# Expert tiles placed behind step 18 of the attention-and-FFN pipeline, with the last pieces of attention and routing between the tiles

**Profiler page.** The page is one execution under the profiler, slowest core; times in us unless marked ns, Lnnn a source line. Parts: engine busy times, 40 slices in busy tenths (PEclk is TensorE's granted clock), DMA queues, the critical chain, the costliest instruction groups (busy, mean ns, idle before and its releaser), DMA issues.

```text
span 1332.8 us, 27511 instructions
## 1 busy us (share of the span) xinstructions
PE 1113.1 (84%) x8482; PEld 914.1 (69%) x8482; DVE 734.5 (55%) x1985; ACT 570.2 (43%) x1256; POOL 449.2 (34%) x612
## 2 busy tenths in 40 slices
PE   3889999999988899999999999989772289998870
PEld 2657676666656798888888888888651267776760
DVE  3666667666651654566666666655434354444543
ACT  2254545555543444444445444444331145553330
POOL 4244444444421111233333333352465100005516
PEclk8799999999985899999999999998555589997885
DMA  6444444444420820011111111120222123334535
GB/s 211 126 135 120 134 117 135 114 122 130 117 81 2 277 71 21 21 40 47 41 39 39 42 42 42 43 68 31 89 75 69 61 82 96 99 102 141 151 120 174
DMA packets 99156, 122.17 MB, mean 92 GB/s; under 512 B 16118, under 2 KB 87996, under 8 KB 99068
## 3 DMA queue, kind: packets, MB, share of 16 engines
q1 hardware_dynamic: 92156, 102.17, 25.5%
q0 software_dynamic: 6912, 18.88, 4.4%
HBM read 64.37 MB, written 56.10 MB: 90 GB/s over the span
## 4 chain that ended last, share of the span: by engine, by line
PE 58%; DVE 14%; issue 8%; ACT 8%; POOL 4%; DMA 2%; POOLq 1%; SPq 1%; another core or an unknown queue 1%; DVEq 1%; ACTq 0%
PE bank L888 4%; PE bank L801 3%; PE bank L1504 3%; PE bank L1506 3%; PE bank L1505 3%; DVE a_negm L1216 2%; PE bank L803 2%; PE bank L802 2%; PE bank L600 2%; PE bank L575 2%; PE bank L590 2%; PE bank L615 2%; PE bank L1517 2%; PE bank L592 2%; PE bank L591 2%
## 5 line engine op out<-in xcount | busy, mean ns | idle before, releaser
L1097 ACT ACTIVATE a_prob<-bank 128x512 f32<-128x512 f32 x192 | 114.6, 598 | 138.4 <-PE bank L888 137.6
L1216 DVE TENSOR_REDUCE a_negm<-bank 128x2 f32<-128x512 f32 (+1 forms) x192 | 129.8, 685 | 34.0 <-PE bank L855 34.0
L1504 PE MATMUL bank<-b_xF_hi,wff_hi 128*128 128x256 f32 x512 | 146.4, 286 | 2.2 <-DVE b_xF_lo L1862 1.4
L1505 PE MATMUL bank<-b_xF_lo,wff_hi 128*128 128x256 f32 x512 | 145.8, 285 | 0.0
L1506 PE MATMUL bank<-b_xF_hi,wff_lo 128*128 128x256 f32 x512 | 145.2, 284 | 0.0
L745 POOL DMA_INDIRECT m_ring<-y_sorted,b_k_rows x64 | 62.2, 972 | 225.4 <-DMA y_sorted<-m_y 159.9
L1321 POOL TENSOR_SCALAR_AFFINE_SELECT a_prob<-a_prob 128x1024 f32<-128x1024 f32 x64 | 70.1, 1096 | 174.2 <-ACT a_prob L1097 174.2
L1870 DVE TENSOR_TENSOR b_hf<-bank,b_sg 128x256 f32<-128x256 f32 x128 | 54.1, 423 | 125.1 <-ACT b_sg L1725 122.6
L1725 ACT ACTIVATE b_sg<-bank 128x256 f32<-128x256 f32 x128 | 49.1, 384 | 152.2 <-PE bank L1506 148.8
L888 PE MATMUL bank<-a_Q,a_K 50*128 50x256 f32 (+1 forms) x512 | 109.4, 317 | 1.7 <-DMA a_Q<-bias_rows 1.7
L855 PE MATMUL bank<-a_K,a_Q 48*128 48x256 f32 (+1 forms) x512 | 108.6, 313 | 0.0
(11 more groups left out here) (269 smaller groups left out, 3281.9 us busy)
## 6 DMA issues: line engine op xcount, KB each, us to landing
scr<-a_split SPq DMA_DIRECT2D x64, 256.0 KB, 2.4
a_Q<-scr SPq DMA_DIRECT2D x192, 64.0 KB, 2.2
a_K<-scr SPq DMA_DIRECT2D x192, 64.0 KB, 2.3
m_xs<-x_sorted SPq DMA_DIRECT2D x78, 128.0 KB
y_sorted<-m_y SPq DMA_DIRECT2D x78, 128.0 KB
x_sorted<-b_r_zeros SPq DMA_DIRECT2D x1, 6016.0 KB, 20.0
parts<-b_split SPq DMA_DIRECT2D x16, 256.0 KB
out<-x_res SPq DMA_DIRECT2D x16, 256.0 KB
```

What stands on the lines that cost most here:

```text
L1097: nc.scalar.activation(o, src, ACT.Exp, scale=float(HD) ** -0.5).then_inc(S.exps, 1)
L1216: nc.vector.tensor_reduce(R.negm[:, p, j, c0:c0 + n], ps[bank][:, :].rearrange("p (h k) -> p h k", h=n), axis=AX.X, op=ALU.max, negate=Tru ...
L1504: pe.matmul(o, wh, xh, start=(c == 0), stop=False)
L1505: pe.matmul(o, wh, xl, start=False, stop=False)
```

**Starting point.**

| what | us |
|---|---|
| three runs: median (lowest to highest) | 1331.33 (1325.21 to 1339.67) |
| the profiled execution: its time | 1334.63 |
| its span, first to last instruction | 1332.8 |
| mean granted TensorE clock in it | 0.894 of full |
| TensorE matmul busy | 1113.1 (84%) |
| DVE, ACT, POOL busy | 734.5, 570.2, 449.2 |

**Reference program.**

```python
x = x + attn0(layernorm(x))          # 16 heads, causal, rope
x = x + ffn0(layernorm(x))           # silu(gate) * up, 1024 wide, then down
x = x + attn1(layernorm(x))          # queries grouped on 4 key/value heads
h = layernorm(x)
scores = h @ Wg.T                    # 8 experts
w = softmax over the top 2 scores, scattered to 8 experts
for e in range(8):                   # 176 wide
    x += w[:, e:e+1] * ((silu(h @ W1[e].T) * (h @ W2[e].T)) @ W3[e].T)
```

**Modification.** Phase 2 ends with step 18 instead of 20, and the barrier between phases 2 and 3 is gone: each engine goes from its list of step 18 to its list of the tiles. What steps 19 and 20 did is put behind single tiles: for sequence 15 the output product, residual add, layer norm and all of routing, for sequence 14 routing from the scores on. On PE these pieces stand behind tiles 0, 1, 3, 5, 7, 9 and 11, on DVE behind tiles 0 to 14. Their transposes and scores use bank 7, so the tiles' `down` has bank 6 alone, and waits for the copy `y` of the tile before. The two memsets and group 0's table (`begin`) stand in DVE's list of step 18, ahead of that step's last DVE work; group 1's table moves from behind tile 4 to behind tile 16. POOL scatters sequences 14 and 15 and fills group 1 while the tiles run. The weights come in 12 chunks of 640 columns in steps 16 to 18, ACT's part of them in pieces m = 4 to 7. Separately, in all steps, `pe_down` stands directly behind `pe_up`, ahead of the attention pieces, save at m = 2.

```diff
-WM_CHUNK, WT_CHUNK = WD_MAIN // NSEQ, -(-NEXP * E // NTAIL)
+NMAIN = 12
+WM_CHUNK, WT_CHUNK = WD_MAIN // NMAIN, -(-NEXP * E // NTAIL)
...
 def down(i, at):
     eng.wait_ge(S.hT_lo, i + 1)
-    if i >= 2:
-        eng.wait_ge(S.y, i - 1)
-    o = ps[6 + i % 2][:, 0:E]
+    if i >= 1:
+        eng.wait_ge(S.y, i)
+    o = ps[6][:, 0:E]
...
+def rest(i):                               # PE, called last in each tile
+    if i == 0:
+        layer["pe_oT"](eng, NSEQ - 1)
+    if i == 1:
+        layer["pe_out"](eng, NSEQ - 1)
+    if i == 3:
+        eng.wait_ge(layer["S"].residual, NSEQ)
+        route.pe_scores(eng, NSEQ - 2)
+    if i == 5:
+        route.pe_pos(eng, NSEQ - 2)
+    if i == 7:
+        eng.wait_ge(route.S.chain, (NSEQ - 2) * route.LINKS + 11)
+        route.pe_xT(eng, NSEQ - 1, 1, 7)
+    if i == 9:
+        route.pe_scores(eng, NSEQ - 1)
+    if i == 11:
+        route.pe_pos(eng, NSEQ - 1)
...
 xT(0)
 xT(1)
+eng.wait_ge(route.S.xT_lo, NSEQ - 1)
+eng.wait_ge(wf.lo1, NMAIN)
+eng.wait_ge(wf.tail, 3 * NTAIL)
...
+def rest(i):                               # DVE, called last in each tile
+    if i == 0:
+        layer["v_oT"](eng, NSEQ - 1)
+    if i == 1:
+        layer["v_res"](eng, NSEQ - 1)
+    if i == 2:
+        route.v_ln(eng, NSEQ - 1)
+    if i == 3:
+        route.v_rank(eng, NSEQ - 2)
+    if i == 5:
+        route.v_index(eng, NSEQ - 2, 0)
+    if i == 7:
+        route.v_lo(eng, NSEQ - 1, 7)
+    if i == 8:
+        route.v_weights(eng, NSEQ - 2)
+    if i == 9:
+        route.v_rank(eng, NSEQ - 1)
+    if i == 11:
+        route.v_index(eng, NSEQ - 1, 1)
+    if i == 14:
+        route.v_weights(eng, NSEQ - 1)
+    if i == 16:
+        v_table(eng, LINKED, 1)
...
 def pool(eng):
+    route.p_ln(eng, NSEQ - 1)
+    route.p_scatter(eng, NSEQ - 2, 0)
+    route.p_scatter(eng, NSEQ - 1, 1)
+    route.p_fill(eng, 1)
...
 for m in range(NM):                        # pe_step
     if live(t):
         pe_up(pe, t, p, m)
+    if m < 2:
+        if live(t - 1):
+            pe_down(pe, t - 1, NM - 2 + m)
+    elif m > 2 and live(t):
+        pe_down(pe, t, m - 2)
...
-    if m < 2:
-        if live(t - 1):
-            pe_down(pe, t - 1, NM - 2 + m)
-    elif live(t):
-        pe_down(pe, t, m - 2)
+    if m == 2 and live(t):
+        pe_down(pe, t, 0)
...
-if isinstance(t, int) and NSEQ <= t < NSEQ + 4 and m % 2:
-    act_weights(act, 4 * (t - NSEQ) + m // 2)
+if isinstance(t, int) and NSEQ <= t < NSEQ + 3 and m >= 4:
+    act_weights(act, 4 * (t - NSEQ) + m - 4)
...
+if isinstance(t, int) and t == last and m == 4:      # v_step
+    X1["begin"](dve)
...
-first, end, last = 6, 14, NSEQ + 4
+first, end, last = 6, 14, NSEQ + 2
...
 B1["run"](pe, "pe")                        # the same on all five engines
+X1["pe"](pe)
 end_of_phase(pe, 2)
-X1["pe"](pe)
-end_of_phase(pe, 3)
```

More of the change, by code:

```diff
@@ L311, in routing, with bank_of, positions @@
             NS = NT * NEXP
-            score_ps = ps[4][:, 0:NS]
-            before_ps = ps[4][:, NS:2 * NS].rearrange("p (j e) -> p j e", j=NT)
-            total_ps = ps[4][:, 2 * NS:3 * NS].rearrange("p (j e) -> p j e", j=NT)
+            LATE = NSEQ - 2
+            def bank_of(s):
+                return ps[7 if isinstance(s, int) and s >= LATE else 4]
+            def positions(s):
+                return [bank_of(s)[:, k * NS:(k + 1) * NS].rearrange("p (j e) -> p j e", j=NT) for k in (1, 2)]
             def pe_scores(pe, s):
@@ L359, in pe_pos @@
                 chosen = R.chosen[:, :, :].rearrange("p j e -> p (j e)")
-                pe.matmul(ps[4][:, NS:2 * NS], maskb[:, 0, :], chosen, start=True, stop=True)
-                pe.matmul(ps[4][:, 2 * NS:3 * NS], R.oneb, chosen, start=True, stop=True)\
+                pe.matmul(bank_of(s)[:, NS:2 * NS], maskb[:, 0, :], chosen, start=True, stop=True)
+                pe.matmul(bank_of(s)[:, 2 * NS:3 * NS], R.oneb, chosen, start=True, stop=True)\
                     .then_inc(S.pos_ps, 1)
@@ L442, in routing, with experts @@
             return out
-        def experts(R, route):
+        def experts(R, route, layer):
             S = Names()
@@ L616, in down @@
                         .then_inc(S.down, 1)
+                def rest(i):
[15 more added lines that the diff above has]
+                        route.pe_pos(eng, NSEQ - 1)
                 at = {}
+                eng.wait_ge(layer["S"].h, NSEQ * INTER0 // P)
+                eng.wait_ge(layer["S"].ffres, NSEQ)
+                eng.wait_ge(route.S.chain, (NSEQ - 3) * route.LINKS + 11)
                 eng.wait_ge(S.table, 1)
@@ L636, in pe @@
                         xT(i + 2)
+                    rest(i)
             def act(eng):
@@ L674, in act @@
                         xT(i + 2)
+                    if i == 0:
+                        layer["act_oT"](eng, NSEQ - 1)
+                    if i == 4:
+                        route.act_xn(eng, NSEQ - 1, 1)
+                    if i == 7:
+                        route.act_tanh(eng, NSEQ - 2)
+                        route.act_hi(eng, NSEQ - 1, 7)
+                    if i == 13:
+                        route.act_tanh(eng, NSEQ - 1)
             def dve(eng):
@@ L722, in dve @@
                         xT(i + 2)
-                    if i == 4:
-                        n = v_table(eng, n, 1)
+                    rest(i)
+                    if i == TOKENS[1].tile:
+                        eng.wait_ge(route.S.weights, NSEQ)
                     if i >= TOKENS[1].tile + 6:
@@ L731, in dve, with begin @@
                     add(k)
+            def begin(eng):
+                for k in range(2):
+                    nc.vector.memset(R.h[:, k, :], 0.0).then_inc(S.count, 1)
+                assert v_table(eng, 2, 0) == LINKED
             def pool(eng):
+                route.p_ln(eng, NSEQ - 1)
+                route.p_scatter(eng, NSEQ - 2, 0)
+                route.p_scatter(eng, NSEQ - 1, 1)
+                route.p_fill(eng, 1)
                 first = 0
@@ L749, in pool @@
                     first = end_item[g]
-            return dict(sp=sp, pe=pe, act=act, dve=dve, pool=pool)
+            return dict(sp=sp, pe=pe, act=act, dve=dve, pool=pool, begin=begin)
         def attention(region):
@@ L2092, in p_step @@
                         route.p_fill(pool, g)
-                if isinstance(t, int) and NSEQ <= t < NSEQ + 4:
+                if isinstance(t, int) and NSEQ <= t < NSEQ + 3:
                     for n in range(4):
```

37 lines of the change are left out of this document (18 added, 19 removed).

**After the run.** Run time went down by 3.2%.

| | median of the runs, us | ratio to before, 95% interval |
|---|---|---|
| before (4 runs) | 1332.18 | |
| after (4 runs, 1285.61 to 1293.89) | 1290.52 | 0.9683 (0.962 to 0.9747) |

The kernel is 3.2% faster, 41.7 us between the medians; the forecast was 1287, its range 1270 to 1304. The profiled execution of after took 1285.61 us, with a span of 1283.9 against 1332.8 before.

A forecast was written before the change was run, and what follows sets the result against it. TensorE was taken to set the pace almost everywhere, save a trough at the barrier before the tiles. From 1332.8 us, -10 - 49 + 4.7 + 7 + 2.5 gave 1288.0 span, forecast as a 1287 us median, range 1270 to 1304.

The forecast's parts named there:

- Products of `down` ahead: Live steps: one more `down` fills PE's wait for ACT's exponentials; -10 us, bounds 0 and -15.1.
- The order gives nothing: Rival, live steps: DVE's or ACT's list sets the step and the wait returns at another piece; 1297 us, chance 0.12.
- Start of the tiles: Steps 19 and 20, barrier and table leave the path; first `up` at 1008.1 against 1057.08, -49 us (-53 to -45).
- Pieces between the tiles: Scores, output products, transposes and positions add 42 products of 0.11 us to PE among the tiles; +4.7 us.
- the pieces stop the tiles: Rival: PE waits at several pieces, the clock falls, tiles 0 to 16 take 1.5 us more each; 1313 us, chance 0.07.
- POOL's bursts: Scatters and fills in a row beside tiles stop ACT once, then the clock falls; +7 us, bounds 0 and 14.
- Cheap tiles: Rival: no stop in POOL's bursts and no hold of DVE by POOL; 1276 us, chance 0.18.
- One bank: `down` waits for the previous tile's `y`: free at full rate, 0.35 us some 7 times during gathers; +2.5 us (0 to 8).
- Group 1's table: It still stops PE for 5.04 us, now behind tile 16; no difference.
- the signs named ahead: First `up` about 59 us earlier, exponentials' wait about 0.5, two-input operations held, tile period 2.67, one ACT gap, tail 40 us.

The follow-up runs named there:

- The two cures: Two kernels on the changed one: group 0's table in step 16 with its last part in step 18 (0.966), or step 18's weight pieces issued first on POOL (0.9665).
- the fills spread: Changed kernel with each of group 1's eight fills waiting for a tile, one every two tiles: ratio 0.963 to the kernel before.
- the spread scatters: Kernel of the run with even gathers, plus scatters of sequences 14 and 15 issued one every two tiles: median 1246.77 us, ratio 0.9354.
- the run with the table in the better gap: Changed kernel with group 0's table in step 16, its last part in step 18 ahead of the memsets: ratio 0.966, gap 79.9 us.
- in another row: Changed kernel with group 1's eight fills still in one row but held back until tile 27's `y`: downs 30 and 31 took 5.29 and 5.35 us.
- the two-bank run: Changed kernel with `down` on two banks again from tile 15 on: ratio 0.9694.
- the run with even gathers: Changed kernel with spread fills, early weights, group 0's table in step 16, group 1's in pieces, plus gathers and adds three per two tiles: 1248.34 us, 0.9349.
- the run with the table early: Changed kernel with group 0's table computed in three parts in steps 16 and 17 instead of step 18: ratio 0.9695, gap 84.9 us.
- the run with the weights early: Changed kernel with step 18's four weight pieces put first in POOL's list of that step: ratio 0.9665, gap 80.4 us.

**Why the prediction was right.**

The time was within 4 us and inside the range, but some of that is luck: errors of single terms cancel. By its terms:

- **Products of `down` ahead**, -10: measured -10.5 in the change and -10.4 alone, with the wait's longest at 0.6 where 0.5 was forecast. Right, size and mechanism. "The order gives nothing" is out.
- **Start of the tiles**, -49: measured -47.6 for the gap. The size was right and the step inside it was wrong. The prediction let POOL's run hold "operations with two SBUF inputs" and so had the table ready before POOL ended, and SP's loads beside that run at no cost. In the trace a one-input operation of the table was held, 6.51 us for 0.19, so the loads too stood behind POOL's run and were on the path: 3.0 us lie between the last cast's end and PE's first transpose. The price came out alike because both readings hang on the end of that run (79.7 us behind the last live `up`; 80.0 was forecast) and add some 4 to 5.5 us to it. The two cures show the hold's price: 5.3 us (79.9) and 4.8 us (80.4).
- **Pieces between the tiles**, +4.7: before, downs 0 to 12 took 45.1 with 7.2 of table stall (8.33 and 4.17 instead of twice 2.65), so 37.9 without; after, 42.1, that is +4.2, with scatter 14's short stop in it, and +2.6 in the run where that is spread (40.5). Over-sized by about 2; "the pieces stop the tiles" is out: PE's only wait in them is one of 0.3 us. Its 1.5 us a tile rested on one slow tile behind the stall (`down` 5, 4.17), not on several.
- **POOL's bursts**, +7 for one stop, bounds 0 and 14: the term that was mis-sized. Downs 13 to 15 lost 10.6 (19.1 against 8.5 with the fills spread), and scatter 14 cost 0.8 (by the spread scatters). Of the two parts of the 7, the lower clock was about right (5 forecast, 3.8 found), and the wait was too short: 2.3 of PE for one stop of ACT, where the trace has four stops and 6.9 us of PE. The clock can cost more behind a short stop too: in the run with the table in the better gap downs 0 to 12 took 44.9 us where the other kernels whose scatter 14 is a row took 40.9 to 42.1. The mechanism was right: it is shown by the fills spread, in another row, and the gathers. "Cheap tiles" is out.
- **One bank**, +2.5: 1.2, by the two-bank run. The trace's 1.3 us to spare held. In the gathers, which the prediction charged with all of it, nothing shows, not even where their stops are gone: tiles 51 to 73 of the run with even gathers took 2.6 to 2.8 us each with one bank.
- **Group 1's table**, no difference: 7.2 before, 6.7 after (14.7 against 8.0).

Sum forecast -44.8 of span, found -48.9, of which -4.2 lie in the first phase, whose code is the same. In the rest, -44.7, the bursts cost about 4 us more than forecast, and the pieces, the bank and the table about 4 less; that these meet is luck. Of the signs named ahead, one failed beside the held operation: ACT had four gaps at the fills, not one.

The Trainium skill's page "SBUF — State Buffer", section "SBUF: two separate sides", names for the lock between VectorE and GpSimd not only VectorE operations with two SBUF inputs but also those in a 2-port performance mode; the prediction counted the first kind only. The trace is in keeping with the second kind (L528, one input, held 6.51 us), though no row shows in which mode L528 ran. The section has the lock last "for the whole instruction": here and in the run with the table early DVE was let in behind none of the four instructions of the run, and stood longer than that.

**What to carry to other kernels.**

Work that is moved beside busy engines brings its bursts along: the eight fills, which before had no tile beside them (every engine stood in the barrier), cost 10.6 us as part of a row of twelve beside tiles, 5 as a row of eight, and nothing that shows when each waited for a tile. Where TensorE is the bound, a stop of another engine can be paid twice, as TensorE's wait and as a lower clock behind it (6.9 and 3.8 us here). A wait on a count of finished tiles is a cheap way to space such transfers, for gathers too (17.9 us here, together with fewer additions a tile). Before a table or other chain of small VectorE operations is placed, look where GpSimd runs long operations over SBUF, and keep the two apart; moving the chain to another step helps only if that step has no such run.

**What was not expected of the hardware.**

- ACT stops in rows of indirect DMAs though it uses none of their data: mostly 1 to 5 us at a time, 6.8 at the longest, in rows of six to twelve issued 1.27 us apart. Rows of four go either way: scatter 14 cost 2.4 to 2.7 us of ACT in every kernel that issues it as a row beside tiles, scatter 15 nothing with the fills spread and 1.1 in three others where it stands alone. The scatters of the live steps, which show no such stop in the trace of before, stopped ACT for 2.1 us twice in after. With every scatter and fill of the tiles alone there was none between the first tile and 1193 us. What ACT lacks in that time isn't shown. If it is its instructions, then the rule of the Trainium skill's "Runtime: NRT & Kernel Launch", section "Instruction fetch mechanics" (streamed ahead, mostly hidden), holds for the steady tiles, which show no such wait, and not inside these rows; no run here separates that from another cause.
- One VectorE operation was held through four GpSimd instructions in succession, 6.51 and 6.65 us in two kernels, while operations that read PSUM went through beside such a run: between 940.58 and 946.65 us of after, POOL's run of step 17, the low parts of L2016 and L2001 took 0.41 and 0.42 us, as without it. It isn't always the whole run: beside the same run L347, with two SBUF inputs, took 0.48 us and ended while the fourth instruction ran, and L361 of the run with the weights early was let in behind the first of four (1.42 us). What decides isn't shown. Both operations that were held through all four had begun while POOL still issued the last indirect DMA of a scatter.
